# A four-layer transformer kernel: the loops of all five engines written out as straight code

**Profile.** How to read it: one execution, slowest core, us unless ns; L and a number is a source line. 1 busy time by engine, 2 the same in 40 slices (tenths; PEclk the granted TensorE clock), 3 DMA queues, 4 the chain that set the end, 5 groups by cost and what they waited for, 6 DMA issues and landing times.

```text
span 1077.6 us, 18196 instructions
## 1 busy us (share of the span) xinstructions
PE 985.1 (91%) x5894; PEld 866.3 (80%) x5894; DVE 804.9 (75%) x1785; ACT 415.2 (39%) x1025; POOL 451.4 (42%) x633
## 2 busy tenths in 40 slices
PE   5899949989995689999999999999999999999876
PEld 4677737767774689999999899999899999999755
DVE  5766896755657877787787678788678778787776
ACT  5132265222332434434334333433343443343553
POOL 6965254111104743443443343343343443475552
PEclk9999979999997889999999999999999999999898
DMA  9421101111100301011011011011010110010002
GB/s 350 152 77 39 44 15 59 60 61 58 68 1 17 140 1 60 1 40 60 1 40 61 2 40 43 17 40 47 16 36 6 59 40 1 30 59 32 1 1 78
DMA packets 12046, 52.71 MB, mean 49 GB/s; under 512 B 1712, under 2 KB 2096, under 8 KB 8880
## 3 DMA queue, kind: packets, MB, share of 16 engines
q1 hardware_dynamic: 11952, 51.47, 13.3%
HBM read 49.37 MB, written 2.10 MB: 48 GB/s over the span
## 4 chain that ended last, share of the span: by engine, by line
PE 79%; DVE 10%; POOL 5%; issue 3%; ACT 2%; DMA 0%; ACTq 0%; DVEq 0%; POOLq 0%
PE bank L1172 19%; PE bank L1174 19%; PE bank L1173 19%; PE bank L1277 5%; PE bank L1278 5%; PE bank L1402 4%; PE bank L1442 3%; PE bank L1283 2%; PE bank L1284 2%; DVE stats L796 2%; DVE stats L811 1%; POOL probs L598 1%; DVE xn_lo L832 1%; DVE sq_lo L887 1%; POOL acc L446 1%
## 5 line engine op out<-in xcount | busy, mean ns | idle before, releaser
L598 POOL TENSOR_SCALAR probs<-probs,row_inv 128x128 f32<-128x128 f32 (+1 forms) x256 | 104.5, 433 | 140.1 <-DVE row_inv L1145 140.1
L736 ACT ACTIVATE probs<-probs,neg_max 128x128 f32<-128x128 f32 (+1 forms) x256 | 113.5, 445 | 97.8 <-DVE neg_max L1055 97.8
L557 POOL TENSOR_TENSOR qT<-q_by_cos,q_by_sin 128x512 f32<-128x512 f32 x64 | 82.4, 1287 | 163.9 <-DVE q_by_sin L1026 163.9
L1021 DVE TENSOR_TENSOR q_by_cos<-bank,cos_sin_T 128x512 f32<-128x512 f32 x64 | 44.2, 691 | 74.2 <-PE bank L1174 70.2
L1026 DVE TENSOR_TENSOR q_by_sin<-bank,cos_sin_T 64x512 f32<-64x512 f32 x128 | 88.1, 688 | 4.0
L722 ACT ACTIVATE pT_hi<-bank 128x512 fp32r<-128x512 f32 x96 | 57.3, 598 | 74.0 <-PE bank L1402 74.0
L1172 PE MATMUL bank<-xn_hi,qkv_odd_hi 128*128 128x256 f32 x256 | 75.8, 296 | 4.8 <-issue 4.8
L1047 DVE CUSTOM_DVE_ANT_0 probs<-bank,masks 128x128 f32<-128x128 f32 (+1 forms) x256 | 77.9, 351 | 1.5 <-PE bank L1442 0.5
L1030 DVE TENSOR_TENSOR pT_lo<-bank,pT_hi 128x512 fp32r<-128x512 f32 x96 | 65.4, 682 | 15.6 <-ACT pT_hi L722 13.3
L1172 PE MATMUL bank<-xn_hi,qkv_even_hi 128*128 128x256 f32 x256 | 75.7, 296 | 0.0
L1174 PE MATMUL bank<-xn_hi,qkv_even_lo 128*128 128x256 f32 x256 | 72.9, 285 | 0.0
(11 more groups left out here) (182 smaller groups left out, 3315.6 us busy)
## 6 DMA issues: line engine op xcount, KB each, us to landing
f_raw<-f_w SPq DMA_DIRECT2D x14, 768.0 KB, 4.3
wo_raw<-a_wo SPq DMA_DIRECT2D x8, 1024.0 KB, 4.8
qkv_even_raw<-l_qkv SPq DMA_DIRECT2D x4, 1536.0 KB, 7.6
qkv_odd_raw<-l_qkv SPq DMA_DIRECT2D x4, 1536.0 KB, 6.4
lwo_even_raw<-l_wo SPq DMA_DIRECT2D x4, 1024.0 KB, 4.8
lwo_odd_raw<-l_wo SPq DMA_DIRECT2D x4, 1024.0 KB, 4.8
a_raw<-a_w SPq DMA_DIRECT2D x8, 320.0 KB, 3.1
x<-x_in SPq DMA_DIRECT2D x8, 256.0 KB, 4.4
```

Of the source, the lines that this page charges most:

```text
L557: nc.gpsimd.tensor_tensor(qT[:, b % 2, :, 2 * j:2 * j + 2, :].rearrange("p t h c -> p h t c"), q_by_cos[:].rearrange("p (h t c) -> p h t c ...
L598: nc.gpsimd.tensor_scalar(probs[:, c], probs[:, c], row_inv[:, j:j + 1], 1.0, ALU.mult, ALU.mult).then_inc(probs_set, 1)
L736: nc.scalar.activation(probs[:, c], probs[:, c], ACT.Exp, bias=neg_max[:, j:j + 1], scale=SCALE, accum_out=row_sum[:, j:j + 1]).then_inc(e ...
```

**Old kernel.**

| | before |
|---|---|
| median of 3 runs | 1076.8 us |
| the profiled execution's own time | 1079.39 us |
| its span | 1077.6 us |
| instructions in the span | 18196 |
| TensorE busy, share of span | 985.1 us, 91% |
| VectorE | 804.9 us, 75% |
| ScalarE | 415.2 us, 39% |
| GpSimd | 451.4 us, 42% |
| chain that ended last | PE 79%, DVE 10%, POOL 5%, issue 3%, ACT 2% |
| instruction queues | 57 packets, 0.93 MB; 37 packets, 0.30 MB |
| mean granted clock of TensorE | 0.965 |

**Task.**

```python
# x: (4, 256, 512), float32
x = x + layernorm(L0_attn(layernorm(x)))   # linear attention: 8 kv heads, D = 128
x = x + layernorm(L0_ffn(layernorm(x)))    # silu(x @ gate.T) * (x @ up.T) @ down.T, FF = 1792
x = x + layernorm(L1_attn(layernorm(x)))   # rope, sliding window of 128, 32 q heads, 8 kv heads
x = x + layernorm(L1_ffn(layernorm(x)))    # dequantized weight 512 x 512, bias

# L0_attn
sig_q = elu(q) + 1.0
retrieved = einsum(sig_q[:, :, ::4, :], M) / (einsum(sig_q[:, :, ::4, :], z) + 1e-6)
output = repeat(retrieved, 4).reshape(b, s, H * D) @ Wo.T

# L1_attn
scores = einsum("bqhgd,bshd->bhgqs", rope(q), rope(k)) * D ** -0.5   # masked to j <= i < j + 128
out = einsum("bhgqs,bshd->bqhgd", softmax(scores), v) @ wo
```

**Patch.** Each of the twelve `Fori` loops in the text (one of them is shared by four engines) becomes a Python `for`, run while the program is built. The same instructions with the same operands are emitted for every pass one after the other, indices and semaphore counts become constants, no loop branch is left, and `wait_apart` adds no increment. The `pe.If` of the gated layer stays.

```diff
--- before.py
+++ after.py
@@ -283,7 +283,7 @@
         def slots(eng, slot):
             for b in range(4):
                 slot(0, 0, b, True, b >= 1, b >= 2)
-            with eng.Fori(0, (KV - 2) // 2) as i:
+            for i in range(0, (KV - 2) // 2):
                 for s in range(2):
                     for b in range(4):
                         slot(2 * i + 1 + s, (1 + s) % 2, b, True, True, True)
@@ -346,13 +346,13 @@
                     .then_inc(lwo_loaded[s], 16)
 
             load_qkv(0, 0)
-            with sync.Fori(1, KV // 2) as i:
+            for i in range(1, KV // 2):
                 for s in range(2):
                     sync.wait_ge(a_lo_set, 2 * i + s - 1)
                     load_a(2 * i + s, s)
                     sync.wait_ge(wo_pairs, 2 * i + s - 1)
                     load_wo(2 * i + s, s)
-            with sync.Fori(1, FT // 2) as i:
+            for i in range(1, FT // 2):
                 for s in range(2):
                     sync.wait_ge(f_lo_set, 6 * i + 3 * s - 3)
                     load_slice(2 * i + s, s)
@@ -372,7 +372,7 @@
                 sync.wait_ge(l_out, 8 * (g - 1))
                 load_lwo(g, s)
 
-            with sync.Fori(1, (KV - 2) // 2 + 1) as i:
+            for i in range(1, (KV - 2) // 2 + 1):
                 for s in range(2):
                     load_group(2 * i + s, s)
             sync.wait_ge(q_proj, 8 * (KV - 1))
@@ -498,7 +498,7 @@
                 prepare_head((2 + s, 2), s, False)
             for s in range(2):
                 split_slice(s, s, 0, 1, None)
-            with pool.Fori(2, KV // 2) as i:
+            for i in range(2, KV // 2):
                 for s in range(2):
                     prepare_head((2 * i + s, i + 1), s, False)
 
@@ -526,7 +526,7 @@
             for k in range(KT):
                 split_qkv(0, 0, k)
             split_pair(2, 0, TILES)
-            with pool.Fori(1, 3) as i:
+            for i in range(1, 3):
                 for odd in (1, 0):
                     split_pair(2 * i + 2 - odd, odd, TILES * (2 * i + 1 - odd))
             norm(2)
@@ -675,7 +675,7 @@
                 nc.scalar.activation(not_read, f_lo[odd][:, :, :].bitcast(F32), ACT.Square,
                                      accum_out=lo_squares[:]).then_inc(squares_set, 1)
 
-            with act.Fori(1, KV // 2) as i:
+            for i in range(1, KV // 2):
                 for s in range(2):
                     head(2 * i + s, s, False)
             square_lows(0, 0, True)
@@ -698,7 +698,7 @@
             for s in range(2):
                 slice_(s, s, 0, True)
             square_lows(1, 1, False)
-            with act.Fori(0, (FT // 2 - 3) // 2) as i:
+            for i in range(0, (FT // 2 - 3) // 2):
                 for odd in (1, 0):
                     for s in range(2):
                         slice_(4 * i + 4 - 2 * odd + s, s, 2 * i + 2 - odd, False)
@@ -938,7 +938,7 @@
 
             head(0, 0, True, False, ())
             head(1, 1, False, False, ())
-            with dve.Fori(1, KV // 2 - 1) as i:
+            for i in range(1, KV // 2 - 1):
                 for s in range(2):
                     head(2 * i + s, s, False, False, ())
             head(KV - 2, 0, False, False, (0, 1, 2))
@@ -996,7 +996,7 @@
             pair(0, 0, True, False)
             for k in range(KT):
                 qkv_low(0, 0, k)
-            with dve.Fori(0, (PAIRS - 3) // 2) as i:
+            for i in range(0, (PAIRS - 3) // 2):
                 pair(2 * i + 1, 1, False, False)
                 pair(2 * i + 2, 0, False, False)
             pair(PAIRS - 2, 1, False, False)
@@ -1257,7 +1257,7 @@
             head(1, 1, False, True, False)
             pe.wait_ge(a_lo_set, 3)
             m_times_wo(2, 0, True)
-            with pe.Fori(1, KV // 2 - 1) as i:
+            for i in range(1, KV // 2 - 1):
                 for s in range(2):
                     head(2 * i + s, s, False, False, False)
             head(KV - 2, 0, False, False, False)
@@ -1338,7 +1338,7 @@
             sum_squares(0)
             turn(1, range(4))
             either(0, 0, True, False)
-            with pe.Fori(0, (FT // 2 - 3) // 2) as i:
+            for i in range(0, (FT // 2 - 3) // 2):
                 either(2 * i + 1, 1, False, False)
                 either(2 * i + 2, 0, False, False)
             either(FT // 2 - 2, 1, False, False)
```

**Outcome.** Change in run time: -1.3%.

The changed kernel took 1063.31 us (median of 4 runs, 1061.29 to 1063.64), the kernel before 1077.18 us in the same comparison. The ratio is 0.987, with a 95% interval of 0.9852 to 0.9887: 13.9 us less, and clear of noise.

The account below looks back on a forecast made before the run. The prediction took TensorE, busy without a break from 421 to 1000 us except at its attention loop's two back edges, to bound the kernel. Sum: 1076.8 - 7 + 0 = about 1070 us, range 1065 to 1077 us.

Parts of the forecast that it names:

- both gaps lie on the path and vanish: TensorE's attention loop, two back edges: idle 2.4 and 2.5 us with nothing else ending there, to be had by the change.
- straight code runs without gaps: TensorE's attention loop: its first pass, all fresh code, runs without gaps, although the change means fetching more code.
- The rival: Attention and gated layer: stalls belong to unread code; attention gaps stay, two more pairs get 1.9 us; 1080.6 us, no separate chance.
- loop passes are fetched anew already: Instruction queues: 1.23 MB, about 64 bytes for each of 18196 instructions run, so loop passes seem to be fetched again already.
- 3.45 us per back edge: TensorE's attention loop: idle time plus clock at each of two back edges, about 7 us to be had.
- 1 us for the clock: Attention back edges: of 1.7 us (19% of 9 us) for the lowered clock, 1 us per edge counted beside idle time.
- the gated layer: I count nothing: Gaps of 1.90, 1.85 and 1.99 us, only the third at a back edge; it may go or another appear; counted 0.
- the register work that constant waits save: Engines' sequencers: constant waits save register work, which no row shows on the path; counted 0.
- the other engines' loops are hidden: Loops of the four engines other than TensorE: hidden behind TensorE.

**Why the prediction was wrong.**

**The cause.** The measured gain is 13.9 us, where about 7 us was forecast. Writing out TensorE's loops alone gave 13.4 of the 13.9 us (1077.63 to 1064.24 us); writing out all the others gave 1.9 us by itself (1075.73 us). The larger part is TensorE's attention loop: with it alone written out the kernel took 1068.43 us, 9.2 us less. At both of its back edges TensorE had stalled with nothing to wait for but its own instructions, and at both the granted clock fell afterwards. The rest of TensorE's gain, 4.2 us by the difference of those two kernels, is mainly the gated layer, which the prediction had put at nothing.

**The stalls are instruction fetches after a jump.** Each packet of TensorE's instruction queue moves 16384 bytes. In straight attention code one comes about every 17 us, and the matmuls don't notice; around the first back edge of before they start at 589.4, 592.1, 595.2 and 599.2 us. The compare-and-branch of that edge stands in the sequencer's record from 591.12 to 594.54 us, and ends just before the matmuls go on. After three matmuls comes the second stall, in which the sequencer records nothing at all; it ends 2.3 us after the packet at 595.2 us started. This holds throughout. The traces of before, of after and of the six experiments have 40 compare-and-branch records of TensorE of 3.3 to 3.8 us, and all others are of 0.31 us or less. In each of the 40 a packet started, and the record ended 2.3 to 2.8 us after that. At the jumps inside the gated layer and the attention the compare-and-branch begins 2.4 to 3.0 us before the last matmul in front of the gap, so most of a jump is hidden and what sticks out is the gap. With loops of one pass each, whose branches never go back, the attention had no stall. The Trainium skill, "Runtime: NRT & Kernel Launch", section "Instruction fetch mechanics", says that instructions are refilled in blocks of 16 KiB and that a taken branch to a target outside what is held "forces a DMA fetch of the target page before execution can continue". The packets and the stalls of these traces agree; the page gives no duration for it, the traces give 3.3 to 3.8 us per jump on the sequencer and 2.4 to 2.5 us of idle time per edge of the attention loop on TensorE.

**Right: that both gaps lie on the path and vanish, and that straight code runs without gaps.** The rival, by which arriving at unread code stalls anyway, failed in the attention. The gated layer's fifth pair, without a gap before, did get one of 1.28 us, but it too stands at a jump, over the form not taken. Before, this pair stood in the second pass of the loop: no packet came on TensorE's queue from 242.4 to 310.8 us, and its branch took 0.2 us or less. So the prediction's reading that loop passes are fetched anew already held for the attention loop and not for this shorter one.

**Wrong in size: "3.45 us per back edge".** The prediction added 2.4 us of idle time and 1 us for the clock, cutting the latter from 1.7 us with no row that asked for it. By the steps from slot to slot an edge cost 4.4 us in the traces: a step of 23.96 us where 20.09 is usual and 0.57 us in the step behind it, then 24.53 where 20.09 is usual. When both edges stayed in a kernel with the other engines' loops written out, one edge fell to half clock and the other didn't, with nearly the same gaps: 24.75 against 23.21 us, so the clock alone is about 1.4 us. The edge at full clock still cost 3.1 us with 2.6 us of idle time. The half microsecond left over is a term that the prediction didn't have: an idle gap is counted from the end of the last matmul, but matmuls overlap (in straight code one of 0.28 us starts every 0.12 us). Before the long gap, 2.20 us lie between two starts (595.28 and 597.48 us) where 0.12 us is usual, so 2.08 us are lost and not 1.93; the short gap adds as much again, and the first matmul behind each gap takes 0.1 us longer. By the medians the two edges are worth 9.2 us and not 7, though 7 lies at the edge of what they allow (6.9 to 12.4 us); by the traces they are worth 8.9 us.

**Wrong in kind: "the gated layer: I count nothing".** That was the step that put the time out of the range: with the attention's 9.2 us alone it would have been about 1068 us, inside. The prediction saw three like gaps, only one at a back edge, and took it that only that one could change. It also counted 0 for the register work that constant waits save, as no row showed it on the path. But all three heads of pairs carry that work, and all three sit behind a jump over the form not taken. Behind the jump TensorE is already idle, so every register instruction there lies on the path. After, the gaps were 0.85, 0.98 and 1.13 us instead of 1.90, 1.85 and 1.99, a fourth one of 1.28 us came and the last one of 1.12 us went: with a small one of 0.3 us in all 4.5 us of idle time instead of 6.9. Beside that, the stretches at half clock behind the gaps at 190 and 241 us were gone: 0.83 to 1.00 over 10 us is up to 1.7 us each, so of the 5.5 us that the layer got shorter, 2.4 are idle time and most of the rest is the clock. (From the first to the last gate matmul it took 163.0 instead of 168.5 us.) With the choice of form left out and the loop kept, the kernel took 1067.82 instead of 1078.38 us, the layer 159.8 us, and it had no issue gap: the loop lengthened a stall that comes with the choice.

**How these gaps got shorter.** Between the last matmul of a pair and the first gate matmul of the next, the sequencer's record shows two parts. The instructions behind the jump (register work, waits, the flag's load) took 1.13, 1.07 and 1.41 us at the three heads before and 0.60, 0.61 and 0.59 us after: 1.8 us less in all. That is the work of the loop's register, which the prediction had put at 0. The first of them came 1.17, 1.17 and 0.98 us after the start of the last matmul before, and 0.65, 0.76 and 0.93 us after it in the changed kernel: 1.0 us less in all, the jump ending sooner.

**Nearly right: the other engines' loops are hidden.** Written out alone they gave 0.5 to 3.6 us. No place for it was found; at the attention loop before, a compare-and-branch took at most 0.07 us on VectorE, ScalarE and GpSimd.

**Still open.** Why a jump of the gated layer ends sooner against the matmuls in one kernel than in another. With one-trip loops the first instruction behind it came 0.8 to 1.3 us after the start of the last matmul, and with TensorE's loops written out 0.8 to 0.9 us. No run moved code while leaving its instructions as they are.

**What to carry to other kernels.**

Look at the engine on the critical path for "issue" gaps at the top of a loop: there most of the price of its back edge is read directly. A loop whose edge shows none, like the linear attention's here, offers no such gap to win; what writing it out alone gives wasn't measured. Add to a gap on TensorE what lies between the starts of matmuls and not only between end and start (0.5 us for the two gaps of an edge here), and what the clock takes after it (about 1.4 us here, in some executions). Don't take a like gap at another branch for untouched because no back edge stands there: look at which branch the sequencer's record shows for 3 us. A data-dependent choice costs too: leaving it out in the gated layer, loops kept, gave 10.6 us, against 13.9 us for all loops of all engines.

**What the runs showed of the hardware.**

- A back edge has no fixed price. In the attention loop one cost 4.4 us, and 1.8 us (a step of 21.90 instead of 20.09 us) when the loop's first pass was written out. In the gated layer's loop the back edge's own compare-and-branch took 0.24 us.
- A compare-and-branch of TensorE either took 0.31 us or less, or 3.3 to 3.8 us with a packet of instructions started meanwhile, which came 2.3 to 2.8 us before its end (40 of the latter in the eight traces). The branches of the other engines at the attention loop took at most 0.07 us.
- In the profiled executions all gaps of 0.59 to 1.81 us at the heads of pairs and at the attention's edges were followed by a full clock. Of the gaps of 1.85 to 2.15 us some were followed by a clock of 0.81 to 0.83 over 9 to 10 us and others by 1.00: with the other engines' loops written out, the two edges of the attention loop had gaps of 2.14 and 2.15 us, and clocks of 0.81 and 1.00. That alone can make about 1.4 us of scatter per gap. The Trainium skill, "TensorE: Matmul & The Clock Gate", section "Part 1: The HAM clock gate (the "warmup" mystery)", says of the start of a kernel that the number of matmuls run at the lower clock varies from run to run with the same code; here it varies behind gaps in the middle of one, as these two edges show.
- Fewer instruction fetches are not faster by themselves: the gated layer had 8 before and 12 after (180 to 320 us), and the 12 went with less idle time.
